# Moving the weighing of the query tables at a head's change in a gated delta-rule kernel

### Which function is being tuned?

```python
def _rotary(x, cos, sin):
    d = x.shape[-1] // 2
    x1, x2 = (x[..., :d], x[..., d:])
    c = cos[:, None]
    s = sin[:, None]
    return jnp.concatenate([x1 * c + x2 * s, -x1 * s + x2 * c], axis=-1)
...
qr = _l2norm(_rotary(q, cos, sin)) * scale
kr = _l2norm(_rotary(k, cos, sin))
...
def step(S, inp):
    q_t, k_t, v_t, b_g, b_beta = inp
    S = S * jnp.exp(b_g)[..., None, None]
    kv = jnp.einsum('mbhk,mbhkv->mbhv', k_t, S)
    dv = (v_t[None] - kv) * b_beta[..., None]
    S = S + k_t[..., :, None] * dv[..., None, :]
    o_t = jnp.einsum('mbhk,mbhkv->mbhv', q_t, S)
    return (S, o_t)
...
mode_w = jax.nn.softmax(mode_logits, axis=-1)
o = jnp.einsum('tmbhv,hm->bthv', ys, mode_w)
```

### What was edited?

ScalarE's eight weighings go from places 10 to 15 into places 14 and 15, the two of the last chunk. The wait for the table pieces is split: the first kind of table waits for its own four pieces, the second kind for the rest. In the step that rotates a head's last pair, VectorE exchanges the first half of the queries with the second half of the keys, so that both halves of the keys come first.

```diff
         ACT_PLACES = [["merge"], ["exp 6"], ["exp 7"], [], ["keys 0"], ["keys 1"], ["keys 2"], ["keys 3"],
-                      ["turn 0"], ["keys 4", "next 0"], ["weigh 0", "keys 5", "turn 1"], ["weigh 1", "keys 6", "next 1"],
-                      ["weigh 2", "keys 7", "next 2"], ["weigh 3", "turn 2", "next 3"], ["weigh 4", "weigh 5"],
-                      ["weigh 6", "weigh 7", "turn 3"]]
+                      ["turn 0"], ["keys 4", "next 0"], ["keys 5", "turn 1"], ["keys 6", "next 1"],
+                      ["keys 7", "next 2"], ["turn 2", "next 3"], ["weigh 0", "weigh 1", "weigh 2", "weigh 3"],
+                      ["turn 3", "weigh 4", "weigh 5", "weigh 6", "weigh 7"]]
...
                     z, p = i // PAIRS, i % PAIRS
-                    if i == 0:
-                        both_reach(act, l_tab, 64 * (h + 1))
-                        if h:
-                            act.wait_ge(rot_q, 2 * B * h)
+                    if p == 0:
+
+                        both_reach(act, l_tab, 64 * h + (32 * (z + 1) if h else 64))
+                    if i == 0 and h:
+                        act.wait_ge(rot_q, 2 * B * h)
...
                     prepares, rotates = real(a), real(b)
+
+                    last = b % B == B - 1
...
-                        products(b, True, 0)
+                        products(b, not last, int(last))
                     if prepares:
                         take(a, 5)
                     if rotates:
-                        total(b, True, 0)
-                        products(b, False, 1)
+                        total(b, not last, int(last))
+                        products(b, last, int(not last))
                     if prepares:
                         take(a, 6)
                     if rotates:
-                        total(b, False, 1)
+                        total(b, last, int(not last))
```

### What did one profiled run look like?

How to read it: one execution, slowest core, us unless ns; L and a number is a source line. 1 busy time by engine, 2 the same in 40 slices (tenths; PEclk the granted TensorE clock), 3 DMA queues, 4 the chain that set the end, 5 groups by cost and what they waited for, 6 DMA issues and landing times. The chain is left out here.

```text
span 4314.2 us, 194233 instructions
## 1 busy us (share of the span) xinstructions
PE 3700.1 (86%) x85713; PEld 3023.6 (70%) x85713; DVE 3549.2 (82%) x6909; ACT 2900.0 (67%) x9768; POOL 379.0 (9%) x220
## 2 busy tenths in 40 slices
PE   4513898899899989998999799979997999969999
PEld 2202787778778867886788688868876888756666
DVE  5766899799979988998899889979997899825665
ACT  5753677777677767776777677767776777744443
POOL 1230000000100100100010000000000000000000
PEclk8755899999999999998999999999999999989999
DMA  4664122221221222222222222222212221121110
GB/s 110 164 174 121 57 63 67 62 63 58 77 58 58 58 77 58 58 64 71 58 60 65 68 59 67 61 66 64 63 58 69 60 63 58 45 72 28 35 35 8
DMA packets 345515, 289.30 MB, mean 67 GB/s; under 512 B 147032, under 2 KB 292320, under 8 KB 342624
## 3 DMA queue, kind: packets, MB, share of 16 engines
q1 hardware_dynamic: 344672, 276.86, 23.2%
HBM read 215.92 MB, written 60.82 MB: 64 GB/s over the span
## 5 line engine op out<-in xcount | busy, mean ns | idle before, releaser
L941 DVE TENSOR_TENSOR run_EL<-run_XL 128x30 f32<-128x30 f32 (+14 forms) x1920 | 644.6, 336 | 66.0
L942 DVE TENSOR_TENSOR run_XL<-run_XL,run_EL 128x30 f32<-128x30 f32 (+14 forms) x1920 | 637.3, 332 | 65.9
L1011 POOL TENSOR_TENSOR run_DB<-run_DB,run_below 128x1024 f32<-128x1024 f32 x128 | 305.6, 2387 | 3145.4 <-DVE run_KP L928 1683.4
L1078 PE MATMUL run_SP<-run_KP 64*32 64x128 f32 x8192 | 556.9, 275 | 27.0 <-DVE run_SC L904 12.8
L814 ACT ACTIVATE run_DB<-run_DB,run_col 128x64 f32<-128x64 f32 x2048 | 541.4, 350 | 4.8 <-POOL run_DB L1011 1.0
L904 DVE TENSOR_TENSOR run_SC<-run_SP,run_DB 128x512 f32<-128x512 f32 x512 | 341.2, 684 | 193.0 <-PE run_SP L1082 118.7
L821 ACT ACTIVATE run_KD<-run_PR,run_col 128x64 f32<-128x64 f32 x2048 | 481.8, 329 | 17.1 <-PE run_PR L1097 9.1
L1078 PEld LDWEIGHTS run_SP<-run_KP 64*32 64x32 f32 x8192 | 414.6, 108 | 95.8 <-issue 74.8
L827 ACT ACTIVATE run_R<-run_KS,run_col 128x64 f32<-128x64 f32 x1792 | 416.9, 326 | 62.4 <-PE run_KS L1105 62.0
L1097 PE MATMUL run_PR<-ident,run_KP 64*64 64x64 f32 x8192 | 301.9, 224 | 153.1 <-ACT run_KD L821 153.1
L834 ACT ACTIVATE run_Sdec<-run_S,run_decay 128x64 f32<-128x64 f32 x1536 | 416.9, 374 | 0.0
(11 more groups left out here) (200 smaller groups left out, 7348.5 us busy)
## 6 DMA issues: line engine op xcount, KB each, us to landing
run_DB<-G_s SPq DMA_DIRECT2D x512, 128.0 KB, 2.9
run_EG<-EG_s SPq DMA_DIRECT2D x512, 128.0 KB, 2.9
KQ_s<-proj_win SPq DMA_DIRECT2D x32, 768.0 KB, 7.4
run_win<-KQ_s SPq DMA_DIRECT2D x256, 96.0 KB, 1.9
run_tab<-TAB_s SPq DMA_DIRECT2D x64, 256.0 KB, 3.6
run_V<-V_s SPq DMA_DIRECT2D x128, 128.0 KB, 3.1
V_s<-proj_vv SPq DMA_DIRECT2D x64, 128.0 KB, 3.1
TAB_s<-tab_tab SPq DMA_DIRECT2D x64, 128.0 KB, 2.4
```

What stands on the lines that cost most here:

```text
L941: v.link(dve.tensor_tensor(e, bcast(XL[:, r + 1:, r], 2, done), bcast(XL[:, r, 0:done], 1, rows), ALU.mult))
L942: less = dve.tensor_tensor(XL[:, r + 1:, 0:done], XL[:, r + 1:, 0:done], e, ALU.subtract)
L1078: pe.matmul(out[64 * e:64 * e + C, p].rearrange("p (z u) i -> p z (u i)", z=2), KP[f, key, p, t0:t1], KP[f, kq, p, t0:t0 + SPAN], start=Tr ...
```

### How fast was the old version?

| what | value |
|---|---|
| median of 3 runs | 4337.47 us (4314.27 to 4340.89) |
| the profiled execution's own time | 4315.98 us |
| its span | 4314.2 us |
| TensorE (PE) matmul, busy | 3700.1 us, 86% |
| VectorE (DVE), busy | 3549.2 us, 82% |
| ScalarE (ACT), busy | 2900.0 us, 67% |
| mean granted TensorE clock | 0.942 |
| weighings (line 844) | 64, median 721 ns each |
| rotation products (lines 921 and 922) | 256 of each, median 1215 and 1217 ns |
| table loads (line 728) | 64, median 3.6 us from issue to landing |

### What did the forecast say?

The prediction took ScalarE to bound the kernel at a head's change. VectorE's 19.0 us idle less a 4 us charge left 15 us, 7 x 15 = 105 us gained: 4232 us expected, range 4195 to 4275 us.

### What happened to the run time?

The edit saved 2.6% of the run time.

The changed kernel took 4213.85 us (median of 4 runs, 4200.56 to 4236.67) against 4333.26 us before, now the median of 4 runs: a ratio of 0.9736, 95% interval 0.9683 to 0.979, so by the ratio about 114 us of 4333 are gone. The profiled execution took 4212.02 us, with a span of 4210.2 us against 4314.2 us.

A forecast was written before the change was run, and what follows sets the result against it.

The forecast's parts named there:

- The wait goes and VectorE's gaps with it: At each change of head: ScalarE's 15.97 us idle leaves VectorE idle 19.0 us; after a 4 us charge, 15 us gained.
- When the pieces land: At a head's change: half the pieces land by about 754, first four weighings don't wait; last four wait until about 762.3.
- The late merge: At a head's change: merge copy starts near 765.5, nearly 4 us late; VectorE's fourth exponential behind it is charged 4 us.
- The rotation: In a head's last step: reordering lengthens nothing, the query's half is one rotation late, and table loads don't come forward.
- The way to a slower kernel: Table pieces land later, the whole wait returns, 5 us of weighing precedes the merge: 7 x 5 = 35 us, about 4372 us.

### Why was the prediction right?

The prediction was about 105 us less, 4232 us, with a range of 4195 to 4275; measured were about 114 us less by the ratio, 4213.85 us. Six further runs of the same kernel, in a set of their own, gave a ratio of 0.979 (0.9753 to 0.9827), about 91 us. The main cause is the one it named: at each change of head ScalarE no longer stands still, in the middle of the state chain, until the new head's table pieces have landed for its first weighing (the instruction that scales one of eight such pieces). With the weighings left in place and only that wait taken out, so that heads 1 to 7 used stale tables at the same work, the kernel took 4226.87 us against 4332.6 us; with half of the wait taken out (57.1 us left of 114.2) it took 4286.37 us.

- **The wait goes and VectorE's gaps with it: right.** The prediction said that 16 us of ScalarE's idle time had become 19 us of idle time on VectorE, which sets the length of a step. The seven steps with a change of head, each taken from the end of one elimination (VectorE's last long task in preparing a pair) to the end of the next, went from 496.2 to 372.8 us, 17.6 us each, at the same VectorE busy time. The Trainium skill, "Perfetto Trace Analysis", section "Per-instruction lifecycle: what the profiler-reported window actually captures", says that the semaphore wait falls outside the window that the profiler reports. The trace agrees: the first weighing reads 0.72 us, and its 15.97 us of waiting stand only as idle time ahead of it.
- **When the pieces land: right in the first half, and nearly so in the second.** It put the first half of the pieces ahead of the first four weighings, which indeed wait for nothing, and had the last four wait. They waited in three of seven changes of head, 1.7 us in all.
- **The late merge: its lateness right, its price mis-sized.** The prediction had the first merge copy, ScalarE's first work in a step, start almost 4 us late and charged all 4 us to VectorE, leaving 15 us gained of 19. The copy was late by that much: in the seven steps it began 7.6 to 9.5 us after the elimination's end, 8.6 on average, where an ordinary step of the kernel before showed 4.4 us (710.79 after 706.41). But for the exponential behind it (the pair's fifth; the prediction counted it as the fourth) VectorE waited 1.31 to 2.87 us, 2.0 on average, against 1.1 on average at the same place before. The five steps whose granted clock stayed at 0.97 or more took 51.27 to 53.19 us, 1.3 us more on average than the 50.85 us of an ordinary step at full clock. Part of the delay was taken up between the copy and the exponential. In the first head the copy was 4.6 us late and the exponential 2.9 us (774.25 after 760.80, where the ordinary step had 716.95 after 706.41), and ScalarE's waits between the two were 0.76 us where the ordinary step had 1.02 and 1.31.
- **What the sum had left out: time lost elsewhere.** Two of the seven steps, 56.30 and 55.81 us, ran at a granted clock of 0.88. In both VectorE had a further gap of 2.84 and 2.77 us behind TensorE's scores, which the five others lacked. The 55 other steps took 11.5 us more than before. Most of that lies in five steps at a clock of 0.79 to 0.93, which took 51.48 to 57.04 us, together 14.9 us more than as many ordinary steps. But of eight steps at 0.83 to 0.93 before, six took only 50.4 to 51.1 us, and all eight together 5.0 us more than ordinary ones, and the mean clock of the 55 steps was 0.983 before and 0.987 after. Why they took longer stays open.
- **The closeness of the sum is in part luck.** In the profiled runs the seven steps gave back 123.4 us where 105 were forecast, and 19.4 us were lost elsewhere, which the sum had at nothing: the two errors left 104.0.
- **The rotation: no effect seen, as forecast.** The prediction held that exchanging two halves of VectorE's rotation neither lengthens anything nor brings the loads forward. Alone it gave a ratio of 1.0014 (0.9992 to 1.0037), and two kernels that differ in nothing else took 4246.55 us with it and 4231.69 us without, with overlapping intervals.
- **The way to a slower kernel**, table pieces that land later than before, didn't come about: at the first change of head they are issued over 13.09 us, after 13.04 before, and begin 11.2 us ahead of the elimination's end, after 11.0 before.

### What carries over to other kernels?

Each engine here runs its instructions in the order written, so a wait in the middle of one engine's program holds up everything behind it. Its price is read on the engine that sets the step: 16 us of idle ScalarE were 19 us of idle VectorE, seven times. To price a move, look for when the awaited data lands, and put the wait at the first place behind that moment on which the serial chain doesn't hang. What the move delays is priced on the same engine: a copy that began 4 us late cost VectorE about 1 us more of waiting than before. Where the data comes in pieces, splitting the wait is worth much by itself: about 51 us here, where the whole change gave 114 and, in further runs, 91.

### What did the hardware show that was not expected?

TensorE's clock fell in a stretch in which TensorE was busy. Windows of 4 us after the change, over the first change of head (length in us; busy time of PE, PEld, DVE, ACT and POOL with instructions; granted clock, DMA share, GB/s):

```profile
762.00:766.00 4.00, 3.90 (x130) 3.47 (x126) 3.97 (x5) 3.22 (x8) 1.19 (x1) 1.00 0.45 133
766.00:770.00 4.00, 2.77 (x118) 2.26 (x108) 3.50 (x5) 3.30 (x7) 0.00 (x0) 1.00 0.19 54
770.00:774.00 4.00, 3.57 (x80) 3.49 (x84) 2.57 (x5) 3.21 (x5) 0.00 (x0) 0.63 0.51 123
774.00:778.00 4.00, 4.00 (x72) 3.39 (x66) 2.58 (x3) 2.62 (x10) 0.00 (x0) 0.50 0.39 124
778.00:782.00 4.00, 4.00 (x78) 3.94 (x76) 3.97 (x5) 1.44 (x4) 0.00 (x0) 0.50 0.17 53
782.00:786.00 4.00, 4.00 (x81) 3.43 (x78) 1.16 (x3) 2.55 (x12) 0.00 (x0) 0.67 0.00 0
786.00:790.00 4.00, 3.99 (x104) 3.19 (x105) 3.97 (x6) 2.26 (x10) 0.00 (x0) 1.00 0.01 4
```

TensorE had the full 2.4 GHz up to 770 us, then half of it (0.50, 1.2 GHz) from 774 to 782 while it was busy all the time, with 72 and 78 matmuls in 4 us where it ran 104 to 130 in the windows at full clock. What preceded the fall was a stretch with 2.77 us of matmuls in 4 us, at the end of which TensorE stood idle and waited for ScalarE's merge copy, the one that the weighings delay. Its timeline has the idle time of 1.66 us in this row:

```profile
770.43 3.16 PE L1067 MATMUL run_PR<-run_XO,run_ZM 32*64 32x32 f32 x64 [1.66 <-ACT run_ZM L797]
```

The Trainium skill, "TensorE: Matmul & The Clock Gate", section "What's actually happening", says that the gate is set by how busy TensorE has been recently, and that activity releases it. The kernel before agrees with that: from 746 to 764 us, with 0.70 us of matmuls, the granted clock was 0.56. The stretch from 774 to 782 us does not fit it, with a clock of 0.50 and TensorE busy throughout. That the short idle time brought on the fall after 770 us was not tried. Two of seven steps with a change of head showed 0.88 over the whole step, and in them TensorE had waited 1.66 and 1.22 us for that copy; in the five others, at 0.97 to 1.00, it was 0.21 to 0.81 us. But in another profiled run of the same kernel a step with such a wait of 2.03 us showed 0.97, and one with 0.76 us showed 0.91, so the length of this wait alone doesn't decide it.

Single runs of one kernel spread together with this clock. On one chip the whole change took 4202.33 us at a mean granted clock of 0.954 and 4259.9 us at 0.938.
